# Two graph layers over an 8192 x 8192 adjacency matrix: tile rows stored with the 16 partition groups taking turns

## The chip, the core and the metric

The kernel runs on one core of one Trainium2 chip. The metric is the device time of one execution in microseconds. The kernel before takes 1477.82 us (median of three runs, 1477.13 to 1484.79).

## What is computed

`x` is 8192 x 128 and `adj` is 8192 x 8192, both float32. Cut to what matters:

```python
neigh = adj @ x
x = layernorm(x + x @ W_self.T + neigh @ W_neigh.T + b0)          # layer 0
A = adj + eye; D = A.sum(axis=1); s = D ** -0.5
x = layernorm(x + relu(s[:, None] * A * s[None, :] @ (x @ W1.T + b1)))   # layer 1
```

Layer 1 needs layer 0's rows, and both layers multiply the whole of `adj`, which at 268 MB is far larger than on-chip memory.

## The kernel before

`adj` is cut on the host, outside the measured time, into 16 x 16 tiles of 512 x 512 values, stored transposed: a tile is one contiguous block of 1 MB in HBM, 128 rows of 2048 floats (8 KB), and row p of it belongs to partition p. A tile (i, j) serves output rows 512 i to 512 i + 511 and the 512 columns of block j.

`STEPS` (from `row_steps` and `last_steps`) lists 416 steps, each of which loads one tile. An "F" step multiplies its tile for layer 0 alone. A "D" step multiplies it for layer 0 and for layer 1 (12 matmuls each), which is possible for the columns whose layer 0 rows are finished. An "L" step (late) loads a tile a second time for layer 1. The last 64 steps, "X", load the tiles of the last four column blocks again for layer 1. There are 160 F, 96 D, 96 L and 64 X steps: 512 products of a tile. The first four block rows and the X steps load one tile for each product; in the later rows D and L steps alternate, so that two tiles carry three products.

For each step the work passes through four engines:

- SyncE (SP) issues the load of the tile into `raw`, a ring of `RAW` = 4 buffers (lines 217 to 223). Before the load of step t it waits for `s_lo`, that is until VectorE is done with step t - 4. The first tile comes in four pieces (line 220). In the first 16 steps SP also loads pieces of `x_t` (line 208).
- ScalarE rounds the tile to `a_hi` (fp32r, line 250; for the X steps the target can be `g_hi` memory). It waits for `s_raw`, the landing, and for the free slot of `a_hi`.
- VectorE computes the remainder `a_lo = raw - a_hi` (line 395).
- TensorE multiplies: 8 matmuls of 128 x 512 with `a_hi` (`high`, line 695) and 4 with `a_lo` (`low`, line 701), 12 for each product of a tile.

`a_hi` and `a_lo` have two slots, four in the last stage. The ends of block rows (bias, transpose, layer norm, scaling) run on ScalarE, VectorE and GpSimd some steps later, from the step numbers written in the loops. GpSimd issues all remaining DMAs of 256 KB each on its own queue: it spills layer 0 results and layer 1 partial sums to HBM and reads them back. Queues q1 (SP) and q0 (GpSimd) run on the same 16 DMA engines of the core.

The lines that the change touches are 220 and 223, and the host's line that stores the tiles.

Of the kernel before, what the change touches and what calls it, by code (L numbers as in the profile page):

```python
# [12 lines left out]
P = 128  # L13
F = 128
MB = 512
KC = MB // P
NB = 16
SB = 4
TILE = KC * MB
RAW = 4  # L20
STAGED = 4
LAST = F - 1
EPS = 1e-5
TINY = 1.2e-38
# [42 lines left out]
def two_layers(nc, tiles, x_t, w0_t, w1_t, b0, b1, eye, out):  # L67
# [3 lines left out]
    x1_spill = nc.dram_tensor("x1_spill", (NB, P, MB), fp32, kind="Internal").ap()  # L71
    low_spill = nc.dram_tensor("low_spill", (NB, P, MB), fp32, kind="Internal").ap()
    out_v = out.rearrange("(i c p) f -> i p c f", c=KC, p=P)

    def loads(t):
        return t // RAW + (t % RAW > 0)
# [17 lines left out]
    with ctx:  # L94
        def sb(name, shape, dt=fp32):
            return ctx.enter_context(nc.sbuf_tensor(name, shape, dt))
# [4 lines left out]
        def sem(name):  # L101
            return ctx.enter_context(nc.semaphore(name))
# [10 lines left out]
        raw = sb("raw", [P, RAW * TILE + MB])  # L113
# [37 lines left out]
        def split(home, more, t):  # L151
            if SLOT[t] < 2:
# [22 lines left out]
                                                                "w1_mean_in_psum", "w1_centred"))  # L175
        s_xs = [sem(f"x_staged{n}") for n in range(STAGED)]
        s_zp, s_zh, s_z = sem("z_in_psum"), sem("z_hi_ready"), sem("z_ready")
        s_raw = [sem(f"raw_loaded{n}") for n in range(RAW)]
# [24 lines left out]
        @block.sync  # L203
        def _(sp):
            def load_x(j):
                if j >= STAGED:
                    sp.wait_ge(s_zp, j - STAGED + 1)
                sp.dma_start(staged[j % STAGED], x_t[:, j * MB:(j + 1) * MB]).then_inc(s_xs[j % STAGED], 16)

            sp.dma_start(wn_t[:, :], w0_t[F:2 * F, :]).then_inc(s_wnld, 16)  # L210
            load_x(0)
            for t, (_, row, col) in enumerate(STEPS):
                if 0 < t < NB:
                    load_x(t)
                if t >= RAW:
                    sp.wait_ge(s_lo, t - RAW + 1)
                n = t % RAW
                if t == 0:
                    for c in range(KC):
                        sp.dma_start(raw[:, c * MB:(c + 1) * MB], tiles[0, :, c * MB:(c + 1) * MB]  # L220
                                     ).then_inc(s_chunk[c], 16)
                else:
                    sp.dma_start(raw[:, n * TILE:(n + 1) * TILE], tiles[row * NB + col, :, :]).then_inc(s_raw[n], 16)

            half = KC // 2
            for c in (0, half):
                sp.wait_ge(s_yhalf, c // half + 1)
                sp.dma_start(out_v[NB - 1, :, c:c + half, :], h2[(NB - 1) % 3][:, c:c + half, :]).then_inc(s_ylast, 16)
            for n in range(3):
                sp.wait_ge(s_yst[n], 16 * len(range(n, NB - 1, 3)))  # L230
            sp.wait_ge(s_ylast, 2 * 16)

        @block.scalar
        def _(act):
            def round_z(j):
                act.wait_ge(s_zp, j + 1)
                nc.scalar.activation(z_hi[:, j, :, 0:LAST], ps_z[j % len(ps_z)][:, :, 0:LAST], ACT.Copy
                                     ).then_inc(s_zh, 1)
# [34 lines left out]
            def fetch_h(row):  # L273
                act.wait_ge(s_tr, row + 1)
                if row > 0:
                    act.wait_ge(s_x1, row)
                nc.scalar.activation(h_v[:, :, 0:LAST], tr_v[:, :, 0:LAST], ACT.Copy).then_inc(s_h, 1)

# [58 lines left out]
        def _(dve):  # L337
            def step_done(op, n):
# [4 lines left out]
            dve.wait_ge(s_wnld, 16)  # L343
            nc.vector.tensor_scalar(wn_t[:, 0:LAST], wn_t[:, 0:LAST], wn_t[:, LAST:F], None, ALU.subtract
                                    ).then_inc(s_wn, 1)
            nc.vector.memset(z_hi[:, :, :, LAST:F].bitcast(fp32), 1.0)
            nc.vector.memset(z_lo[:, :, :, LAST:F].bitcast(fp32), 0.0)
            nc.vector.memset(eps[:, :], EPS)
# [3 lines left out]
            def rest_of_z(j):  # L352
                dve.wait_ge(s_zh, j + 1)
                nc.vector.tensor_tensor(z_lo[:, j, :, 0:LAST], ps_z[j % len(ps_z)][:, :, 0:LAST],
                                        z_hi[:, j, :, 0:LAST].bitcast(fp32), ALU.subtract).then_inc(s_z, 1)
# [320 lines left out]
        def _(pe):  # L676
# [6 lines left out]
            def project_x(j):  # L683
                pe.wait_ge(s_xs[j % STAGED], 16 * (j // STAGED + 1))
                if j >= len(ps_z):
                    pe.wait_ge(s_z, j - len(ps_z) + 1)
                for c in range(KC):
                    done = nc.tensor.matmul(ps_z[j % len(ps_z)][:, c, :], staged[j % STAGED][:, c * P:(c + 1) * P],
                                            wn_t[:, :], start=True, stop=True)
                done.then_inc(s_zp, 1)  # L690
# [175 lines left out]
```

## Time and profile before

| | |
|---|---|
| median of three runs | 1477.82 us (1477.13 to 1484.79) |
| the profiled execution, its own time | 1488.24 us |
| its span in the trace | 1486.4 us |
| TensorE busy in it | 1463.4 us |
| bytes moved by the DMA engines | 472.16 MB, mean 318 GB/s |
| granted TensorE clock, mean | 0.998 |

The span runs from the program's first instruction to its last. Busy time of TensorE counts overlapping, pipelined matmuls; it says that some matmul was under way, not that they followed each other at the closest spacing. The profile cuts the span into 40 slices and gives the busy share of each engine and of the DMA engines in each.

### The profile page before, as it was taken

What the parts mean: (1) busy time and instruction counts of PE and PEld (TensorE: products, weight loads), DVE (VectorE), ACT (ScalarE), POOL (GpSimd) and SP (SyncE); (2) the same over time, 40 slices, a digit from 0 to 9 for tenths busy, and PEclk for the clock granted to TensorE, in tenths of its full rate; (3) what the DMA queues carried; (4) which work ended last, traced back from release to release, by engine and by line L of the source; (5) the groups of instructions that cost most, each with busy time, mean ns of one, the idle gap of its engine ahead of it and who ended that gap; (6) DMA issues with size and microseconds to landing.
All of it is one profiled execution on the core that took longest, in us unless ns stands there. A gap on an engine that the chain in (4) does not pass through costs nothing.

```text
span 1486.4 us, 16505 instructions
## 1 busy us (share of the span) xinstructions
PE 1463.4 (98%) x6508; PEld 1193.1 (80%) x6508; DVE 1076.1 (72%) x921; ACT 877.4 (59%) x620; POOL 267.6 (18%) x266
## 2 busy tenths in 40 slices
PE   8999999999999999999999999999999999999997
PEld 6878778888888888887888888888888888777875
DVE  6889887778686757566575765656756755798997
ACT  5667665656565546455464544544544544677885
POOL 0021201202020202020020200200200231363453
PEclk9999999999999999999999999999999999999999
DMA  9999999889898978888797887887887899999995
GB/s 355 348 368 358 366 374 349 328 326 345 318 347 304 349 271 304 300 271 328 271 333 281 290 282 266 294 281 267 295 284 269 292 387 337 339 371 352 373 345 189
DMA packets 74077, 472.16 MB, mean 318 GB/s; under 512 B 8992, under 2 KB 9632, under 8 KB 20880
## 3 DMA queue, kind: packets, MB, share of 16 engines
q1 hardware_dynamic: 63328, 440.76, 80.8%
q0 software_dynamic: 10672, 30.35, 6.4%
q8 instruction: 51, 0.84, 0.2%
q14 instruction: 26, 0.21, 0.0%
HBM read 452.99 MB, written 17.83 MB: 317 GB/s over the span
## 4 chain that ended last, share of the span: by engine, by line
PE 75%; DMA 10%; DVE 8%; ACT 3%; issue 3%; POOL 1%; SPq 0%; DVEq 0%; ACTq 0%
PE acc L695 25%; PE acc L701 13%; PE own L695 12%; PE late L695 12%; DMA raw<-tiles 10%; PE own L701 6%; PE late L701 6%; DVE a_lo L395 4%; DVE g_lo L395 2%; ACT a_hi L250 2%; PE acc L709 1%; ACT g_hi L250 1%; DVE stats L411 1%; POOL shift L626 0%; PE ps_tr L717 0%
## 5 line engine op out<-in xcount | busy, mean ns | idle before, releaser
L395 DVE TENSOR_TENSOR a_lo<-raw,a_hi 128x2048 fp32r<-128x2048 f32 x383 | 875.2, 2289 | 383.7 <-ACT a_hi L250 382.3
L250 ACT ACTIVATE a_hi<-raw 128x2048 fp32r<-128x2048 f32 x383 | 733.8, 1918 | 538.2 <-PE own L695 246.1
L695 PE MATMUL acc<-a_hi,z_lo 128*128 128x512 f32 x1020 | 403.9, 396 | 2.6 <-ACT a_hi L250 2.6
L695 PE MATMUL acc<-a_hi,z_hi 128*128 128x512 f32 x1020 | 397.5, 390 | 0.0
L701 PE MATMUL acc<-a_lo,z_hi 128*128 128x512 f32 x1024 | 276.9, 392 | 2.0 <-DVE a_lo L395 1.7
L701 PEld LDWEIGHTS acc<-a_lo,z_hi 128*128 128x128 f32 x1024 | 189.9, 188 | 49.0 <-DVE a_lo L395 10.5
L695 PEld LDWEIGHTS acc<-a_hi,z_lo 128*128 128x128 f32 x1020 | 191.5, 188 | 45.8 <-ACT a_hi L250 3.6
L695 PEld LDWEIGHTS acc<-a_hi,z_hi 128*128 128x128 f32 x1020 | 191.6, 188 | 40.8 <-issue 1.9
L695 PE MATMUL own<-a_hi,g_lo 128*128 128x512 f32 x428 | 167.1, 390 | 1.2 <-ACT a_hi L250 1.2
L695 PE MATMUL own<-a_hi,g_hi 128*128 128x512 f32 x428 | 166.5, 389 | 0.0
L695 PE MATMUL late<-a_hi,g_lo 128*128 128x512 f32 x384 | 152.8, 398 | 0.0
L695 PE MATMUL late<-a_hi,g_hi 128*128 128x512 f32 x384 | 149.5, 389 | 0.0
L701 PE MATMUL own<-a_lo,g_hi 128*128 128x512 f32 x428 | 114.7, 390 | 0.5 <-DVE a_lo L395 0.5
L701 PE MATMUL late<-a_lo,g_hi 128*128 128x512 f32 x384 | 102.7, 389 | 0.0
L695 PEld LDWEIGHTS own<-a_hi,g_lo 128*128 128x128 f32 x428 | 80.4, 188 | 18.1 <-issue 1.5
L701 PEld LDWEIGHTS own<-a_lo,g_hi 128*128 128x128 f32 x428 | 80.2, 188 | 18.0 <-DVE a_lo L395 1.4
L695 PEld LDWEIGHTS own<-a_hi,g_hi 128*128 128x128 f32 x428 | 80.3, 188 | 16.5
L695 PEld LDWEIGHTS late<-a_hi,g_lo 128*128 128x128 f32 x384 | 72.1, 188 | 16.8 <-issue 1.9
L695 PEld LDWEIGHTS late<-a_hi,g_hi 128*128 128x128 f32 x384 | 72.1, 188 | 16.7 <-issue 1.9
L701 PEld LDWEIGHTS late<-a_lo,g_hi 128*128 128x128 f32 x384 | 72.1, 188 | 15.1
L596 POOL DMA_DIRECT2D low_spill<-raw x20 | 17.6, 878 | 356.7 <-DVE raw L449 356.7
L395 DVE TENSOR_TENSOR g_lo<-raw,g_hi 128x2048 fp32r<-128x2048 f32 x32 | 73.0, 2285 | 6.9 <-ACT g_hi L250 6.8
(147 smaller groups left out, 1024.8 us busy)
## 6 DMA issues: line engine op xcount, KB each, us to landing
raw<-tiles SPq DMA_DIRECT2D x415, 1024.0 KB, 6.6
low_spill<-raw POOLq DMA_DIRECT2D x24, 256.0 KB, 6.1
wide<-x_t POOLq DMA_DIRECT2D x16, 256.0 KB, 7.5
x_spill<-x POOLq DMA_DIRECT2D x16, 256.0 KB, 6.2
z_lo<-low_spill POOLq DMA_DIRECT2D x16, 256.0 KB, 8.4
z_hi<-x_spill POOLq DMA_DIRECT2D x15, 256.0 KB, 6.5
low_spill<-low_own POOLq DMA_DIRECT2D x12, 256.0 KB, 6.0
out<-h POOLq DMA_DIRECT2D x5, 256.0 KB, 6.6
```

The costliest lines, as they stand in the source:

```text
L250: nc.scalar.activation(a_hi_at[t], raw[:, n * TILE:(n + 1) * TILE].rearrange("p (c m) -> p c m", c=KC), ACT.Copy).then_inc(s_hi, 1)
L395: nc.vector.tensor_tensor(a_lo_at[t], raw[:, n * TILE:(n + 1) * TILE].rearrange("p (c m) -> p c m", c=KC), a_hi_at[t].bitcast(fp32), ALU.s ...
L411: done = nc.vector.bn_stats(stats[:, c, :], from_h[:, c, :])
L596: pool.dma_start(low_spill[row, :, :], low_late, accum_op=ALU.add).then_inc(s_latest, 16)
L695: done = nc.tensor.matmul(bank[:, :], part[:, c, :], a_hi_at[t][:, c, :], start=first and c == 0 and part is lo, stop=False)
L701: done = nc.tensor.matmul(bank[:, :], hi[:, c, :], a_lo_at[t][:, c, :], start=False, stop=final and c == KC - 1)
L709: nc.tensor.matmul(acc[row % 2][:, :], ws_t[:, :], wide[:, :], start=False, stop=True).then_inc(s_row, 1)
```

## The change

The host stores each tile as 8 x 16 x 2048: the 128 rows are seen as 16 groups of 8 partitions, and the memory holds first row 0 of every group, then row 1 of every group, and so on. Partition 8 e + i (group e, place i) now stands at row 16 i + e of the tile. The load reads it with a source pattern of three dimensions, `woven`: 16 groups (step 8 KB), 8 places (step 128 KB), 2048 contiguous floats. What lands in each partition of `raw` is the same as before, and so are the bytes and the length of a contiguous row.

```diff
@@ -19,6 +19,7 @@
 TILE = KC * MB
 RAW = 4
 STAGED = 4
+GROUPED = 16
@@ -71,6 +72,10 @@
     out_v = out.rearrange("(i c p) f -> i p c f", c=KC, p=P)
+
+    def woven(n):
+
+        return tiles[n, :, :, :].rearrange("i e f -> e i f")
@@ -217,10 +222,10 @@
                 if t == 0:
                     for c in range(KC):
-                        sp.dma_start(raw[:, c * MB:(c + 1) * MB], tiles[0, :, c * MB:(c + 1) * MB]
+                        sp.dma_start(raw[:, c * MB:(c + 1) * MB], woven(0)[:, :, c * MB:(c + 1) * MB]
                                      ).then_inc(s_chunk[c], 16)
                 else:
-                    sp.dma_start(raw[:, n * TILE:(n + 1) * TILE], tiles[row * NB + col, :, :]).then_inc(s_raw[n], 16)
+                    sp.dma_start(raw[:, n * TILE:(n + 1) * TILE], woven(row * NB + col)).then_inc(s_raw[n], 16)
@@ -848,7 +853,7 @@
     arrays = {
-        "tiles": np.ascontiguousarray(tiles).reshape(nb * nb, P, KC * MB),
+        "tiles": np.ascontiguousarray(tiles.reshape(nb * nb, GROUPED, P // GROUPED, KC * MB).transpose(0, 2, 1, 3)),
```

The order of the instructions on TensorE, VectorE, ScalarE and GpSimd is the same in both programs, with the same waits. On SP the order is the same too, and only the form of the tile loads differs. The start of SP's program before (the sizes are those of the written side, `raw`):

```order
L208 DMA h<-x_t 128x512
L220 DMA raw<-tiles 128x512 x4
L208 DMA x<-x_t 128x512
L223 DMA raw<-tiles 128x2048
L208 DMA low_own<-x_t 128x512
L223 DMA raw<-tiles 128x2048
```

The same place in the changed program, where the written side has a dimension of length 1 more, to go with a source of three dimensions, and the loads of `x_t` are as before:

```order
L213 DMA h<-x_t 128x512
L225 DMA raw<-tiles 128x1x512 x4
L213 DMA x<-x_t 128x512
L228 DMA raw<-tiles 128x1x2048
L213 DMA low_own<-x_t 128x512
L228 DMA raw<-tiles 128x1x2048
```

Nothing moved; 4 loads of a quarter tile and 415 loads of a tile changed their form.

## Rows read from the trace of the kernel before

**Rows 1.** The page: span, busy time of three engines, and slices.
```profile
span 1486.4 us, 16505 instructions
...
PE 1463.4 (98%) x6508; PEld 1193.1 (80%) x6508; DVE 1076.1 (72%) x921; ACT 877.4 (59%) x620; POOL 267.6 (18%) x266
...
DMA  9999999889898978888797887887887899999995
GB/s 355 348 368 358 366 374 349 328 326 345 318 347 304 349 271 304 300 271 328 271 333 281 290 282 266 294 281 267 295 284 269 292 387 337 339 371 352 373 345 189
```

**Rows 2.** Chain that ended last, shares of the span, from the page.
```profile
PE 75%; DMA 10%; DVE 8%; ACT 3%; issue 3%; POOL 1%; SPq 0%; DVEq 0%; ACTq 0%
```

**Rows 3.** Stretches: length, busy PE, PEld, DVE, ACT, POOL, clock, DMA share, GB/s.
```profile
37.00:300.00 263.00, 259.71 (x1164) 210.04 (x1163) 216.86 (x182) 176.08 (x110) 43.42 (x37) 1.00 0.95 357
300.00:1272.00 972.00, 971.61 (x4277) 797.69 (x4276) 648.19 (x458) 519.44 (x300) 122.67 (x132) 1.00 0.85 304
1272.00:1475.00 203.00, 197.25 (x907) 158.61 (x906) 183.48 (x230) 158.51 (x184) 95.11 (x82) 1.00 0.91 342
...
1400.00:1486.00 86.00, 74.57 (x347) 59.95 (x345) 73.92 (x109) 61.17 (x79) 38.69 (x36) 0.97 0.76 284
```

**Rows 4.** Who waited for whom: us in total, times, longest.
```profile
DVE a_lo L395 <- ACT a_hi L250: 382.3, 275, 2.8
...
ACT a_hi L250 <- DMA raw<-tiles: 70.7, 63, 3.9
...
ACT g_hi L250 <- DMA raw<-tiles: 18.6, 20, 2.3
```

**Rows 5.** Two products of a tile on TensorE, from the timeline.
```profile
85.07 0.39 PE L695 MATMUL acc<-a_hi,z_lo 128*128 128x512 f32 x1
...
86.89 1.07 PE L701 MATMUL acc<-a_lo,z_hi 128*128 128x512 f32 x4
87.79 0.39 PE L695 MATMUL acc<-a_hi,z_lo 128*128 128x512 f32 x1
```

**Rows 6.** One pair of a D and an L step, from the chain in order of time.
```profile
1207.41 1.81 PE late L695 x8
...
1215.57 1.81 PE late L695 x8
```

**Rows 7.** Queues: packets, MB, share of 16 engines' span.
```profile
q1 hardware_dynamic: 63328, 440.76, 80.8%
q0 software_dynamic: 10672, 30.35, 6.4%
```

**Rows 8.** Stretches of 5 us, columns as in rows 3.
```profile
105.00:110.00 5.00, 3.77 (x17) 2.80 (x16) 2.19 (x2) 2.26 (x2) 0.00 (x0) 1.00 1.01 418
200.00:205.00 5.00, 4.61 (x20) 3.08 (x18) 3.91 (x2) 3.82 (x2) 0.00 (x0) 1.00 1.00 418
45.00:50.00 5.00, 5.00 (x32) 4.44 (x31) 4.26 (x3) 2.60 (x3) 0.00 (x0) 1.00 0.96 312
250.00:255.00 5.00, 5.00 (x24) 4.14 (x23) 2.43 (x2) 3.40 (x2) 0.00 (x0) 1.00 0.92 298
```

**Rows 9.** The tile loads of line 223: issue time on SP, and landing.
```profile
L223 SPq DMA_DIRECT2D raw<-tiles x415: 327/328/637, 4.0 to 1461.4; - x139
...
DMA to landing us min/median/max: 4.6/6.6/13.2
```

**Rows 10.** What SP waited for before the tile loads.
```profile
SPq L223 <- DVE a_lo L395: 1223.5, 381, 5.5
```

**Rows 11.** The two passes over a tile, from the page: busy, mean ns | idle before.
```profile
L395 DVE TENSOR_TENSOR a_lo<-raw,a_hi 128x2048 fp32r<-128x2048 f32 x383 | 875.2, 2289 | 383.7 <-ACT a_hi L250 382.3
L250 ACT ACTIVATE a_hi<-raw 128x2048 fp32r<-128x2048 f32 x383 | 733.8, 1918 | 538.2 <-PE own L695 246.1
```

## The prediction

> **What bounds the kernel now.** I read the page first. TensorE is busy 98% of a span of 1486.4 us, and the DMA engines 80 to 100% in every slice [rows 1]: two resources lie close together, and the change touches one of them. The chain that ended last gives TensorE 75% and transfers 10% [rows 2]. The stretches tell where each binds. From 300 to 1272 us TensorE is busy 971.61 of 972 us while the DMA engines stand at 0.85. From 37 to 300 us and from 1272 to 1475 us they stand at 0.95 and 0.91, and TensorE has gaps [rows 3]. The waits agree: ScalarE waited 70.7 + 18.6 us for tiles, while SP, which issues them, waited 1223.5 us for VectorE to free a buffer [rows 4, 10].
>
> The reason is a matter of spacing. One product of a tile is 12 matmuls, from 85.07 to 87.79 us: 2.72 us [rows 5]. F and X steps need a tile of 1.049 MB for each product. A pair of a D and an L step takes 1215.57 - 1207.41 = 8.16 us for two tiles, so 4.08 us a tile [rows 6]. The queue q1, which carries the tiles, moves 440.76 MB in 80.8% of the span, 1201 us, so 367 GB/s while it works, 2.86 us a tile [rows 7]. That is more than 2.72 and less than 4.08: tiles bind where one serves one product, TensorE where two serve three.
>
> At their cleanest the DMA engines moved 418 GB/s over 5 us, fully busy, and at their worst 298 and 312 at a share of 0.92 and 0.96 [rows 8]. At 418 GB/s the bytes of q1 would take 1054 us and a tile 2.51 us. So 147 of the 1201 us are packets slower than the clean ones.
>
> **The change, part by part.** Bytes, row length, number of loads, buffers, waits and all other engines' programs stay. Three things change.
>
> *The issue.* 415 loads take SP 328 ns each (median) [rows 9]. What the form with three dimensions costs no row shows. From below: nothing, or the 328 ns less; from above I take 637 ns, the longest in the same row. SP spends most of its time waiting [rows 10] and issues one tile in 2.7 us or more, so it stays hidden behind transfers in flight. Where the queue is short the landing comes up to 0.3 us later. If all 83 waits of ScalarE for tiles (63 + 20) [rows 4] grew by that, it would be 25 us; I put it at 0 in the sum, because in my forecast the queue is never short, and at up to 25 us in the rivals.
>
> *The places read.* The addresses that the 16 engines read at one time may now lie side by side, and the rows of one group lie 128 KB apart in place of 8. The most that better reading can give is the 147 us of slow packets, of which those in the 466 us where tiles bind count: 147 x 466 / 1486 = 46 us, cut off by TensorE, which has only 23 us of idle time in the span (1486.4 - 1463.4) [rows 1]. The worst row, 298 GB/s, would be 3.52 us a tile: in the 466 us, 466 x (3.52 / 2.86 - 1) = +108 us.
>
> *The places written.* A load has to be divided over 16 engines. The written side is 128 partitions, the read side is now 16 groups outermost. A division that both sides allow is one group for each engine: eight neighbouring partitions, one after the other. If the old division gave each engine its own part of on-chip memory, and the new one sends two engines into the same part at the same time while another part is idle, then a pair gets what one engine had. No row shows such sharing; the bounds are arithmetic. Never at the same time: 1.0 times the clean duration. Always: 2.0 times. Engines that start a load together begin with sharing; each slow packet [rows 8] shifts one against the other, and with the shift spread evenly from none to full the mean is 1.5. Since time passes slower while they share, and every fresh start brings them together, I take 1.65, which is nearer to the even spread than to permanent sharing.
>
> In the Trainium skill, "SBUF — State Buffer", section "Door 1: The DMA port swizzle", partitions 0-3 and 32-35 share one of 16 ports and 4-7 and 36-39 another; "DMA: Bandwidth & Descriptors", "The descriptor swizzle", says that in a plain load over 128 partitions an engine takes just the partitions of one port. By these pages groups 0 and 4 would meet at each port, and so on for all pairs. The same section of the Trainium skill's "SBUF — State Buffer" gives 196 GB/s for a load that reaches 8 ports, by which the first term of the sum below would be 440.76 / 0.196 = 2249 us and the whole about 2400 us. Against this stands only that the rows here tell the rate, 418 GB/s, and not which engine writes where.
>
> **The sum.** DMA becomes the bound of the whole kernel, since a tile takes 1.65 x 2.51 = 4.14 us, above 2.72 and just above 4.08. So the time is the work of the queues: 1054 x 1.65 = 1739 us for q1, 6.4% of 1486.4 = 95 us for q0 [rows 7], a third of the 147 us of slow packets, 49 us, since a queue that is never empty starts less often from nothing, and about 20 us at the two ends (4.0 us before the first whole tile is issued, and 25 us less what lies beside it behind the last issue at 1461.4) [rows 9]. That is 1903 us, +28% on the 1488.24 us of the profiled execution. This lies 10.4 us above the median of the runs; taking that off, I forecast **1890 us**. Everything else is covered: TensorE's 1463 us, VectorE's 1076 and ScalarE's 877 [rows 1] each fit into 1890, and a buffer is free 1.92 + 2.29 us after landing [rows 11], so that of four buffers in a round of 4 x 4.14 us two or three stand in the queue.
>
> **The rivals.**
>
> 1. *Sharing, but weak.* The engines slide apart and stay apart, factor 1.3: a tile takes 3.26 us and binds only in the 466 us. With slow packets as now (147 / 416 = 0.35 us a tile) that is 3.61 against 2.86: 466 x 0.26 = +122 us, about 1600 us. It is the lower end of the same mechanism. The upper end, factor 2.0: 2108 + 95 + 49 + 20, less 10, is 2260 us. In that case TensorE would be idle a third of the time; its clock fell to 0.97 where it was busy 74.57 of 86 us [rows 3], so a loss by the clock is possible too and is in the upper tail.
>
> 2. *No sharing; the longer issue or the 128 KB step costs a little.* Place: the landings in the 466 us. Price: between 0 and 25 us for the issue and up to 108 for reading; about 1500 us. For it: the tiles bind there already, so each 1% on them costs nearly 5 us. In the Trainium skill, "DMA: Bandwidth & Descriptors", "Latency and other measured facts", steps of large powers of two between partitions read slower, 207 against 214 GB/s at 512 KB. By that 3% the time would be about 1490; 128 KB is less, and no row shows a step of this size in a tile.
>
> 3. *Faster.* Neighbouring addresses read at one time remove slow packets, and each engine has its own target as before. Place: the same 466 us. It decides as soon as a tile comes in less than 2.86 us, and ends when it reaches 2.72, where TensorE binds: 466 x (1 - 2.72 / 2.86) = 23 us, which is also TensorE's idle time. So 1455 us at best, 1463 with two thirds of it. For it: the clean 418 GB/s exists [rows 8]. Against it: nothing in the rows says that the slow packets come from the addresses.
>
> 4. *Nothing.* The change does not do what it says: the engines did not stand in lockstep before, or the generator of the transfers divides them as before, and the order in memory does not matter. 1478 us.
>
> **How the numbers follow.** Sharing, with a factor of 1.3 or more, has 0.76, because the read side's outermost count went from 128 to 16 and the division must follow it. Rival 2 has 0.10, rival 3 0.08, rival 4 0.06. Of no change (less than 0.5%, about what a measurement of this kernel can tell) I count rival 4 and a part of rival 2: 0.07. Slower 0.85, faster 0.08. The range: rivals 3 and 4 and a little of rival 2 lie below 1500, about 0.15; above 2200 lies about 0.05. So 1500 to 2200 us; within the sharing case alone, 1600 to 2200.
>
> **What would show it.** In the changed profile: the DMA engines at 9 in all slices with 250 GB/s or so in place of 318; ScalarE's wait for tiles some 400 us in place of 89; SP's loads landing after 10 us or more in place of 6.6; TensorE busy 75 to 80%. The step on the issue is right if line 228 takes 328 to 637 ns and SP's waits stay. The forecast is wrong if any 5 us stretch of back-to-back tile loads shows more than 400 GB/s regularly, or if 300 to 1272 us keeps its length. A factor far from 1.65 with the rest as said would be a wrong size, not a wrong mechanism.

## The result and the profile after

The changed kernel takes 1873.84 us (median of four runs, 1845.46 to 1904.02) against 1479.87 us before (1477.13 to 1484.79). It is 1.252 times as long, interval 1.248 to 1.256. Its executions lie 3% apart, and this ratio is formed over the two shorter ones (1845.46 and 1861.22 us), since the two longer ones count as slow; the medians over all four give 1.266. The profiled execution is one of the longer two: 1886.46 us, with a span of 1884.7 us. The forecast was 1890 us, the range 1500 to 2200 us.

The page after, with the lines that answer to [rows 1], [rows 2] and [rows 7]:

```profile
span 1884.7 us, 16505 instructions
...
PE 1606.2 (85%) x6508; PEld 1182.6 (63%) x6508; DVE 1085.1 (58%) x921; ACT 878.6 (47%) x620; POOL 189.5 (10%) x266
...
DMA  9999999999999999999999999999999999999996
GB/s 221 225 234 241 247 243 250 242 246 248 263 278 279 260 270 263 235 236 258 261 269 259 264 272 255 252 274 258 239 239 250 252 257 263 252 254 252 248 248 166
DMA packets 74077, 472.16 MB, mean 251 GB/s; under 512 B 8992, under 2 KB 9632, under 8 KB 20880
...
q1 hardware_dynamic: 63328, 440.76, 93.9%
q0 software_dynamic: 10672, 30.35, 6.4%
...
DMA 74%; DVE 13%; ACT 10%; PE 2%; issue 1%; SPq 0%; POOL 0%; DVEq 0%; ACTq 0%
```

Packets and bytes are the same to the last one: 63328 on q1, 440.76 MB. The mean over the span is 251 in place of 318 GB/s. The packets of q1 took 93.9% of 1884.7 us, 1770 us, in place of 1201. That is 249 GB/s while it works, in place of 367, and 1.68 times the 1054 us of the clean rate. The DMA engines are at 9 in every slice but the last, and the chain went from 10% transfers to 74%. The same stretches as in [rows 3] and, last, the first of [rows 8] (length, busy PE, PEld, DVE, ACT, POOL, clock, DMA share, GB/s):

```profile
37.00:300.00 263.00, 199.79 (x768) 134.57 (x766) 146.71 (x127) 116.08 (x75) 14.23 (x23) 0.97 1.02 239
300.00:1272.00 972.00, 876.57 (x3598) 657.51 (x3598) 570.74 (x414) 456.94 (x267) 72.93 (x95) 1.00 1.02 259
...
105.00:110.00 5.00, 4.55 (x16) 2.44 (x14) 2.29 (x1) 2.45 (x2) 0.00 (x0) 1.00 1.01 234
```

In 105 to 110 us the transfers are back to back as before, and the rate is 234 in place of 418 GB/s. From 300 to 1272 us TensorE ran 3598 matmuls in place of 4277: the stretch that TensorE had bound is bound by transfers too. Waits, and the tile loads at the line that was 223 (answering to [rows 4], [rows 10] and [rows 9]):

```profile
ACT a_hi L255 <- DMA raw<-tiles: 811.8, 346, 4.5
DVE a_lo L400 <- ACT a_hi L255: 667.0, 348, 4.2
...
SPq L228 <- DVE a_lo L400: 1492.0, 381, 10.2
```

```profile
L228 SPq DMA_DIRECT2D raw<-tiles x415: 536/537/642, 4.9 to 1854.2; - x139
...
DMA to landing us min/median/max: 8.7/13.2/23.4
```

In the median an issue takes SP 537 ns in place of 328, and a load lands after 13.2 us in place of 6.6. The chain in order of time (start, us, what) shows the new loop of a buffer: rounded, subtracted, loaded again. A round takes 18 us, in which each of the four buffers passes one tile, 4.5 us a tile in this stretch:

```profile
104.12 13.60 DMA raw<-tiles
...
117.75 1.92 ACT a_hi L255
...
119.69 2.31 DVE a_lo L400
...
122.02 13.95 DMA raw<-tiles
```

### The profile page after: what moved, and what is told of

Read it like the earlier page. It is cut to its first block, busy times and chain, and to the rows that moved or that the text cites. A ratio compares the mean times of both kernels' runs of the same rounds, so it can differ in the third digit from the quotient of the medians.

```text
span 1884.7 us, 16505 instructions
## 1 busy us (share of the span) xinstructions
PE 1606.2 (85%) x6508; PEld 1182.6 (63%) x6508; DVE 1085.1 (58%) x921; ACT 878.6 (47%) x620; POOL 189.5 (10%) x266
## 3 DMA queue, kind: packets, MB, share of 16 engines
q1 hardware_dynamic: 63328, 440.76, 93.9%
q0 software_dynamic: 10672, 30.35, 6.4%
## 4 chain that ended last, share of the span: by engine, by line
DMA 74%; DVE 13%; ACT 10%; PE 2%; issue 1%; SPq 0%; POOL 0%; DVEq 0%; ACTq 0%
DMA raw<-tiles 74%; DVE a_lo L400 12%; ACT a_hi L255 10%; DVE g_lo L400 1%; PE acc L700 1%; ACT g_hi L255 0%; PE late L700 0%; PE own L700 0%; PE acc L706 0%; PE own L706 0%; SPq L225 0%; SPq L213 0%; PE late L706 0%; SPq L228 0%; POOL rstd L636 0%
## 5 line engine op out<-in xcount | busy, mean ns | idle before, releaser
L255 ACT ACTIVATE a_hi<-raw 128x2048 fp32r<-128x2048 f32 x383 | 733.3, 1915 | 908.6 <-DMA raw<-tiles 811.8
L700 PE MATMUL acc<-a_hi,z_lo 128*128 128x512 f32 x1020 | 431.0, 423 | 128.3 <-ACT a_hi L255 127.7
L700 PE MATMUL acc<-a_hi,z_hi 128*128 128x512 f32 x1020 | 408.3, 400 | 0.0
L700 PEld LDWEIGHTS acc<-a_hi,z_lo 128*128 128x128 f32 x1020 | 196.4, 193 | 243.1 <-ACT a_hi L255 199.0
L706 PE MATMUL acc<-a_lo,z_hi 128*128 128x512 f32 x1024 | 293.1, 408 | 37.8 <-DVE a_lo L400 37.4
L706 PEld LDWEIGHTS acc<-a_lo,z_hi 128*128 128x128 f32 x1024 | 183.7, 190 | 125.2 <-DVE a_lo L400 92.7
L700 PEld LDWEIGHTS acc<-a_hi,z_hi 128*128 128x128 f32 x1020 | 197.2, 193 | 36.3 <-issue 0.5
L255 ACT ACTIVATE g_hi<-raw 128x2048 fp32r<-128x2048 f32 x32 | 61.2, 1913 | 65.7 <-DMA raw<-tiles 62.2
## 6 DMA issues: line engine op xcount, KB each, us to landing
raw<-tiles SPq DMA_DIRECT2D x415, 1024.0 KB, 13.2
```

The lines of the kernel that those rows point to most:

```text
L255: nc.scalar.activation(a_hi_at[t], raw[:, n * TILE:(n + 1) * TILE].rearrange("p (c m) -> p c m", c=KC), ACT.Copy).then_inc(s_hi, 1)
L700: done = nc.tensor.matmul(bank[:, :], part[:, c, :], a_hi_at[t][:, c, :], start=first and c == 0 and part is lo, stop=False)
L706: done = nc.tensor.matmul(bank[:, :], hi[:, c, :], a_lo_at[t][:, c, :], start=False, stop=final and c == KC - 1)
```

## Experiments

Three theories stood after the result. **S, sharing**: the form of the source pattern sets which engine gets which partitions, and with 16 groups two engines meet at one target. **R, reads**: rows 128 KB apart, or 16 engines in one 128 KB region, are slow. **I, issue**: the 537 ns cost the time.

### The form without the order, the order without the form

`e2_form_only` keeps the pattern of 16 groups, with the groups one behind the other and 1 KB unused behind each, so that it cannot be folded into 128 rows (shown without the host's line, which adds the 1 KB):

```diff
-        return tiles[n, :, :, :].rearrange("i e f -> e i f")
+        return tiles[n, :, 0:P // GROUPED * TILE].rearrange("e (i f) -> e i f", f=TILE)
```

> The form of the changed kernel (source of 16 groups x 8 places) with the memory of the kernel before: the groups stand one behind the other again, with 1 KB of unused space behind each, so that the pattern cannot be folded into 128 rows. Theory S (two engines meet at one target, because each engine gets one group of eight partitions): the places read do not matter, so this stays where the change is, 1840 to 1910 us, q1 near 250 GB/s while it works. Theory R (reads of rows 128 KB apart, or all engines in one 128 KB region, are slow): back to the kernel before, 1475 to 1500 us. Theory I (the issue of 537 ns in place of 328 costs the time): stays slow, about 1870 us, since the form is the same.

`e1_groups_of_four` is the changed kernel with `GROUPED = 32` in place of 16: 32 groups of four partitions, memory woven.

> The change with 32 groups of four partitions in place of 16 of eight; rows of the groups still stand in turn, now 256 KB apart within a group, and the source keeps three dimensions. Theory S: 32 groups over 16 engines can be divided so that each engine gets two groups of four that lie in one target, as in the plain load; then the rate is back and the time is 1465 to 1500 us. If the engines take groups 2e and 2e + 1 instead, it stays at 1870. Theory R: slow, 1870 us or more, since the step is twice as long. Theory I: slow, about 1870 us, as the issue is the same.

`e4_groups_of_four_plain_memory` is e2 with `GROUPED = 32`: a source of three dimensions, with the unused 1 KB behind each group.

> 32 groups of four, standing one behind the other with 1 KB unused behind each: neither the order in memory nor the division of the changed kernel, only a source of three dimensions. Theory S: 1475 to 1500 us; against e1 it tells what the order in memory alone does, and against the kernel before what the longer issue alone does, at most 25 us. Theory R: as before, 1475 to 1500. Theory I: about 1870 us.

`e3_rows_128KB_apart` is the kernel before with the 16 tiles of a block row woven in memory, so that neighbouring rows of a tile lie 128 KB apart (shown with one of its lines):

```diff
-sp.dma_start(raw[:, n * TILE:(n + 1) * TILE], tiles[row * NB + col, :, :])
+sp.dma_start(raw[:, n * TILE:(n + 1) * TILE], tiles[row, :, col, :])
```

> The plain load of the kernel before (128 rows of 8 KB, issue of 328 ns) from a memory in which the 16 tiles of a block row are woven: neighbouring partitions of a tile lie 128 KB apart. Theory S: within 2% of the kernel before, 1470 to 1510 us. Theory R: slow, 1600 to 1900 us. Theory I: as the kernel before. The Trainium skill, 'DMA: Bandwidth & Descriptors', 'Latency and other measured facts', has 207 against 214 GB/s for steps of 512 KB, by which it would be some 1490 us at most.

Measured, each against the kernel before on the same chip:

| | median us | ratio, interval | SP issue, median |
|---|---|---|---|
| e2, 16 groups, memory plain | 1874.91 | 1.266 (1.260 to 1.272) | 536 ns |
| e1, 32 groups, memory woven | 1485.72 | 1.0025 (1.0012 to 1.0037) | 535 ns |
| e4, 32 groups, memory plain | 1488.88 | 1.0041 (1.0028 to 1.0054) | 535 ns |
| e3, 128 rows, 128 KB apart | 1481.42 | 0.9996 (0.998 to 1.001) | 328 ns |

The queue line of the page of e2, then that of e1:

```profile
q1 hardware_dynamic: 63328, 440.76, 93.9%
```

```profile
q1 hardware_dynamic: 63328, 440.76, 80.3%
```

S alone fits all four. The whole loss is in e2, which reads memory as before; e1 has the change's idea in memory and steps twice as long, and loses nothing. R falls with e1, e2 and e3. I falls with e1 and e4, which issue as slowly; what the form costs in itself is 0.25 to 0.41%, 4 to 6 us, and both intervals lie above 1. The order in memory does nothing that can be told: the ratios of e1 and e4 lie 0.16% apart and their intervals overlap. That e2 has a ratio 1% above that of the changed kernel is not explained; executions of that kernel lie 3% apart.

The traces do not name the engine that carries a packet. That an engine gets one group of eight partitions, and which engines meet, is therefore a reading that fits these runs, and not seen.

### Loads alone

`m1_loads_alone` leaves out both graph layers, as do all runs whose names begin with m. Each of these runs was executed once. Its seven stages differ in one line each:

```python
sp.dma_start(raw[:, at(n)], tiles[t, :, :])          # plain: stages 1 and 4
sp.dma_start(raw[:, at(n)], woven(t, 16))            # 2 and 5; 3 with 32
sp.dma_start(raw[0:64, at(n)], tiles[t, 0:64, :])    # 6
sp.dma_start(raw[32:96, at(n)], tiles[t, 0:64, :])   # 7
```

> No graph layer at all, only loads from one core with nothing beside them: x goes to memory on chip and out again, and between the two stand seven stages of tile loads, each on its own function. (1) 32 plain loads of 128 rows, four in flight; (2) 64 loads in the changed form, 16 groups of eight; (3) 32 in the form with 32 groups of four; (4) 16 plain loads one at a time; (5) 16 of the changed form one at a time; (6) 32 loads of 64 rows (512 KB) into partitions 0 to 63; (7) the same into partitions 32 to 95. Theory S: stage 1 and 3 at 400 to 425 GB/s; stage 2 at 230 to 270; stage 5, where all engines start together each time, is close to factor 2, so that a load takes 2.3 to 2.6 us longer than in stage 4. If the shared thing is a place on chip that a partition number belongs to, so that 0-31 and 32-63 share places and 64-95 do not, stage 7 runs at 390 to 425 GB/s and stage 6 at about half, 200 to 215. Theory C (the sharing came from other work of the kernel, the passes of ScalarE and VectorE over the same buffers): stage 2 as fast as stage 1. Theory G (a pattern of 16 groups makes fewer engines work, not sharing): stage 2 shows packets as short as stage 1, about 309 ns for 8 KB, and a DMA share near one half. The Trainium skill, 'SBUF — State Buffer', 'Door 1: The DMA port swizzle', has 0-63 on eight of 16 ports, which is the case of stage 6.

Stretches inside stages 1, 2, 3, 5, 6 and 7, in this order (length, busy POOL, clock, DMA share, GB/s of all queues):

```profile
25.00:90.00 65.00, 0.00 (x0) 1.00 1.01 423
110.00:390.00 280.00, 0.00 (x0) 1.00 1.01 216
420.00:485.00 65.00, 0.00 (x0) 1.00 1.01 423
575.00:680.00 105.00, 0.00 (x0) 1.00 0.64 147
695.00:765.00 70.00, 0.00 (x0) 1.00 1.01 204
775.00:815.00 40.00, 0.00 (x0) 1.00 0.97 375
```

With nothing beside the loads the changed form runs at 216 against 423 GB/s: factor 1.96, for 280 us without a drift. That is below the 230 to 270 GB/s expected: alone, the loads share nearly all the time. All 16 engines are busy all the time (share 1.01), so G falls, and no other work is needed for it, so C falls. Loaded one at a time, a tile landed after 7.0 us in place of 4.8 us (medians), 2.2 us more, just under the 2.3 to 2.6 expected. Stages 6 and 7 have the plain form, the same rows and 16 busy engines, and differ only in the partitions written: 0 to 63 at 204, 32 to 95 at 375 GB/s (somewhat under the 390 expected, at a share of 0.97). So the thing shared belongs to the place on chip. That partitions 0-31 and 32-63 have the same ones fits both stages, though no run loaded 0-31 alone. The Trainium skill, "SBUF — State Buffer", section "Door 1: The DMA port swizzle", says so with its ports, eight for 0-63; by that, the trace agrees.

### Late loads only, F and X loads only

Both take the changed form for some kinds of step and the plain one, from a second copy of the tiles, for the rest (`WOVEN` is "L" in d1 and "FX" in d2; shown without the host's lines):

```diff
-                else:
+                elif kind in WOVEN:
                     sp.dma_start(raw[:, n * TILE:(n + 1) * TILE], woven(row * NB + col)).then_inc(s_raw[n], 16)
+                else:
+                    sp.dma_start(raw[:, n * TILE:(n + 1) * TILE], plain[row * NB + col, :, :]).then_inc(s_raw[n], 16)
```

> The changed form and memory for the 96 L loads alone; all other loads plain, from a second copy of the tiles. Theory S with slack: the L loads stand in pairs with D loads, where TensorE needs 8.16 us for two tiles; 2.86 + 4.2 is 7.1 us, so nearly nothing shows, 1480 to 1520 us. Theory P (each load in the changed form costs the same wherever it stands, 391 us / 416): 1568 us.

> The changed form and memory for the 160 F and 64 X loads alone; D and L loads plain. Theory S with slack: these are the loads of which each feeds one product of 2.72 us; the 128 of the first four block rows and of the last stage cost some 1.4 us each, 180 us, and the bursts of four to eight F loads at the head of the 12 later block rows some 8 us a row, 100 us: 1720 to 1790 us. Theory P: 1688 us.

d2 took 1762.48 us (1742.75 to 1792.84), ratio 1.186 (1.178 to 1.193), as S had it; the 1688 us of P lie below all its executions. d1 took 1603.61 us (1576.27 to 1606.56; three of the four from 1601.35 up), above both theories: the slack was not enough. The stretch 300 to 1272 us of d1:

```profile
300.00:1272.00 972.00, 910.42 (x3888) 722.53 (x3888) 595.89 (x428) 477.85 (x278) 106.11 (x100) 0.99 0.96 271
```

The DMA share went from 0.85 to 0.96 and matmuls from 4277 to 3888. A price of 1.68 for a changed load was too low here; `m4_what_shifts_them`, below, has a better one.

### Moving the engines of a pair against each other

If two engines meet because both write four packets into one place and then four into the next, a delay of one of them must end it. `m2_shift_the_pairs` is loads alone, in the changed form, with two transfers from HBM to HBM put between them. They have 4 and 12 rows of 32 KB, and the trace has 4 and then 12 packets of 32 KB for them, so at most 4 and 12 engines carry them. That these are the first ones is an assumption of the theory:

```python
sp.dma_start(spare[0:4, 0:PUSH], rows[240:244, 0:PUSH])      # after 24 loads
sp.dma_start(spare[0:12, 0:PUSH], rows[240:252, 0:PUSH])     # after 48
```

> Loads alone again, no graph layer, all in the changed form (16 groups of eight), four in flight without a break. After 24 loads a transfer from HBM to HBM on the first 4 engines alone (four pieces of 32 KB) pushes them back by about four packets of 8 KB; after 24 more loads a second one on the first 12 engines. Theory S: two engines that meet (0 and 4, 1 and 5, and so on) write four packets into one place and four into the next, so a shift by four packets ends the meeting and stays. First 24 loads: 214 GB/s, packets 613 ns. Next 24: the pairs among engines 0 to 7 are free, those among 8 to 15 are not, so each load is still as slow as its slowest engine, 214 GB/s, but the mean packet falls to some 450 ns and the DMA share to 0.75 or so. Last 48: all pairs free, 390 to 425 GB/s at packets near 310 ns. If the reads or the form itself were slow, all three are at 214 GB/s.

Before the first, between the two, and twice after the second (columns as for m1):

```profile
30.00:120.00 90.00, 0.00 (x0) 1.00 1.01 220
140.00:235.00 95.00, 0.00 (x0) 1.00 1.01 229
260.00:320.00 60.00, 0.00 (x0) 1.00 1.02 319
330.00:400.00 70.00, 0.00 (x0) 1.00 1.01 315
```

The same loads went from 220 to 319 GB/s and stayed near it (315) until the stream ended, some 150 us later. The form, the reads and the number of engines are the same in all rows: the rate hangs on the timing of the engines against each other, and a shift stays. Two parts of the forecast missed. The rate was 319 in place of 390 or more. And after the first transfer alone, which by the theory frees the pairs among eight engines and leaves these idle for part of the time, the share stayed at 1.01 in place of 0.75 and the rate rose only to 229. So which engines form the pairs, and whether it is pairs, stays open.

`m3_how_far_shifted` varies the length of the two transfers, which here follow each other at once:

> Loads alone, all in the changed form, four stages from an empty queue; in each 8 loads, then the two transfers on the first 4 and the first 12 engines back to back, then 24 loads without a break. The pieces are 12, 28, 48 and 60 KB; in the run before 32 KB took 1.37 us, so 43 ns a KB, and a packet alone 0.31 us: shifts of 1.7, 3.9, 6.6 and 8.3 packets. Theory S is periodic: with a shift of d packets (d up to 4) a pass over eight packets takes 16 - 2 d packet times, and beyond four it climbs again, back to 16 at eight. So 267, 410, 255 and 220 GB/s. Theory W (what the transfers do is to wake the engines or to spread them once, and more is as good or better): 12 KB little, and 28, 48 and 60 KB equal or rising.

After 12, 28, 48 and 60 KB:

```profile
70.00:160.00 90.00, 0.00 (x0) 1.00 1.01 228
220.00:290.00 70.00, 0.00 (x0) 1.00 1.01 288
350.00:410.00 60.00, 0.00 (x0) 1.00 1.01 302
480.00:560.00 80.00, 0.00 (x0) 1.00 1.02 246
```

228, 288, with the 319 of m2 at 32 KB, then 302 and 246: up and down again. W excludes that, and a meeting that comes round again has this shape. The sizes forecast from a period of eight packets (267, 410, 255, 220) did not come: the peak stands later and lower, and how the shift adds up is open.

`k5_shift_in_the_kernel` puts the two transfers of 32 KB into the changed kernel, behind steps 20 and 26.

> The changed kernel with the same two transfers once, behind the tile loads of steps 20 and 26. Theory S with restarts: the shift frees the pairs only until a queue runs empty; then all engines start the next load together and meet again. So the tile loads are faster for some tens of us after it, and the whole stays within 3% of the changed kernel, 1810 to 1900 us. Against it: if a shift stays for good, the kernel comes near the one before, 1480 to 1550 us.

It took 1887.23 us, 1.274 (1.270 to 1.278) times the kernel before: nothing won, within the 1810 to 1900 us forecast, though above the 1874 us of the changed kernel and not below. Faster loads for some tens of us were forecast too. SP issued the two transfers at 110.2 and 135.6 us. A stretch before both and one after both, in the changed kernel and then in k5 (columns as in [rows 3]):

```profile
85.00:110.00 25.00, 18.63 (x79) 12.42 (x77) 12.66 (x8) 10.62 (x8) 0.00 (x0) 1.00 1.02 232
165.00:225.00 60.00, 47.05 (x174) 30.28 (x172) 35.42 (x30) 27.33 (x17) 4.42 (x7) 0.99 1.01 240
```

```profile
85.00:110.00 25.00, 19.69 (x84) 14.21 (x83) 13.25 (x8) 11.44 (x9) 0.00 (x0) 0.93 1.02 245
165.00:225.00 60.00, 48.86 (x181) 30.99 (x179) 36.34 (x31) 29.06 (x18) 4.05 (x7) 1.00 1.01 259
```

k5 was ahead by 13 GB/s before the first transfer, where the two programs are still the same, and by 19 after the second. There is no jump like that from 220 to 319. So these two transfers changed next to nothing in the kernel; whether a shift did not come about there, or came and was undone by restarts, the run does not tell. The engines stand at a share of 1.01 to 1.02 in all four stretches, and no queue that ran empty is seen in them.

### Why 1.68 in the kernel and 1.96 alone

> Loads alone, three stages. (1) 32 loads in the changed form: 214 to 220 GB/s. (2) 64 of them while GpSimd loads pieces of 256 KB over its own queue, one after the other: if the other queue is what shifts the engines of a pair in the kernel, the packets of 8 KB fall from 600 ns to some 500 within 100 us, as they do in the changed kernel; if it is not, they stay at 600 and only the bytes are shared. (3) 48 loads, plain and changed form in turn, as D and L loads stand in the run with late loads only: if the plain loads keep the engines as they are, each changed load costs factor 2, so a pair takes 2.5 + 4.9 = 7.4 us, 283 GB/s, and 96 of them cost 2.4 us more than plain each, which is what that run needs to explain its 110 us (826 us of transfers in 972 us leave 146 us of room); with 1.68 a pair would take 6.7 us, 313 GB/s, and the room would nearly do.

Stretches in its three stages, in order:

```profile
25.00:165.00 140.00, 0.00 (x0) 1.00 1.02 216
250.00:480.00 230.00, 8.60 (x16) 1.00 1.02 226
510.00:675.00 165.00, 0.00 (x0) 1.00 1.01 283
```

The rate counts the bytes of both queues. The queues in the second stretch, 250 to 480 us (packets, MB, share of 16 engines):

```profile
q1 hardware_dynamic: 6517, 47.43, 93.4%
q0 software_dynamic: 1360, 4.46, 8.2%
```

The tiles alone are 47.43 MB in 230 us, 206 GB/s, fewer than the 216 with nothing beside them. How far the sharing goes is better read from the packets of 8 KB of the tile loads, whose mean duration in the traces is 313 ns for the plain loads of m1, 614 here in the first stage and 592 in the second. So loads on the other queue hardly change the sharing. Plain and changed loads in turn ran at 283 GB/s, 7.4 us a pair. If a plain one takes its 2.5 us there, 4.9 us are left for the changed one, factor 2. With that price d1 comes out nearer: 96 loads x 2.4 us = 230 us, less 146 us of room, is 84 us, 1562 us; the 1576 to 1607 us are 1 to 3% above that.

> Loads alone, all in the changed form, three stages: (1) 33 loads with three in flight, (2) 32 with two in flight, (3) 64 with four in flight while GpSimd stores pieces of 256 KB from memory on chip to HBM, one after the other. In the changed kernel the packets fell from 583 ns in the first 100 us to 500 to 540 later; the loads of the other queue alone gave 592. If a short queue is the cause (a leading engine has to wait for the next load), stage 1 or 2 shows packets of 540 ns or less. If the stores are, stage 3 does. If neither, all three stay between 590 and 615 ns, at 215 GB/s or somewhat less with two in flight, and the cause lies in something that only the kernel has: the passes of ScalarE, VectorE and TensorE beside the loads, or loads that are issued at uneven times.

Three in flight, two in flight, and four beside stores from the chip to HBM, then the queues in the last of these stretches:

```profile
25.00:160.00 135.00, 0.00 (x0) 1.00 1.01 219
190.00:330.00 140.00, 0.00 (x0) 1.00 1.02 218
360.00:600.00 240.00, 12.47 (x23) 1.00 1.02 253
```

```profile
q1 hardware_dynamic: 7468, 54.41, 91.8%
q0 software_dynamic: 1920, 6.29, 9.8%
```

A short queue changes nothing: packets of 8 KB take 604 and 609 ns. Stores do, though less than the 253 says, since their own 6.29 MB, 26 GB/s, are in it. The tiles alone are 54.41 MB in 240 us, 227 GB/s in place of 219, 4% more. Their packets fell to 529 ns, near the 524 of the changed kernel; a good part of the time won goes to the stores.

Stores are not all of it. The changed kernel issues its first one, of `x_spill`, at 146.6 us, and just before that it is already faster than the loads alone:

```profile
110.00:146.00 36.00, 28.89 (x102) 20.26 (x102) 22.40 (x29) 16.76 (x12) 4.34 (x7) 0.91 1.01 234
```

That is 234 GB/s, with packets of 565 ns and only 0.07 MB on q0. And over the whole span q0 moves 30.35 MB in 1884.7 us, loads and stores together, 16 GB/s in place of the 26 GB/s of stores in m5. So stores can shorten the packets, and something else in the kernel does so too. What it is, and how much each of the two does, is open; no run of the kernel was made without stores.

## Why the prediction was right, and where it was not

- **What bounds**: as read. In the 466 us where each tile feeds one product, transfers bound already; at 4.5 us a tile they bound the middle as well.
- **The issue**: forecast 328 to 637 ns, measured 537. Forecast at 0 us because it hides behind the queue; in the changed kernel the DMA engines stand at a share of 1.02, so they do not wait for it. Where the queue runs short, as at the old rate, e1 and e4 put 4 to 6 us on it, within the 25. SP's waits for VectorE, which were to stay, grew from 1223.5 to 1492.0 us, as each round of a buffer is longer.
- **The places read**: bounds of -23 and +108 us. Nothing: e3 at 0.9996, e1 and e4 0.16% apart. The rival of a long step falls. The Trainium skill, "DMA: Bandwidth & Descriptors", section "Latency and other measured facts", has a small loss for copies between HBM tensors at a step of 512 KB, 207 GB/s where the full rate is 214; at 128 KB no run here shows one, nor at the 256 KB of e1.
- **The places written**: the term 1739 + 49 = 1788 us for q1 measured 1770. The mechanism was right: the form alone brings the loss (e2), and what is shared belongs to the partitions written (m1). The reason for the number was not, and that 1.65 lies so near to 1.68 is luck. I let slow packets spread the engines evenly between factors 1 and 2. Alone they stay at 1.96 for 280 us. Stores bring the packets of 8 KB down to 529 / 313 = 1.69 times the plain ones, but the kernel is below 1.96 before its first store (565 / 313 = 1.81), by something that is not known. At 1.96 the term would be 2066 us, some 300 us more: the reasoning left that much open.
- **q0**: 95 us forecast, 6.4% of 1884.7 = 121 measured: its packets took longer too, for the same 30.35 MB. That they wait at the same places is likely and not shown. This and the q1 term missed in opposite directions.
- **ScalarE's wait** for tiles was forecast at some 400 us and is 811.8 us before `a_hi` alone. I had set it to the growth of the span and forgot that ScalarE, at 878.6 us busy, waits for something in the other 1000 us anyway: in the kernel before, mostly for TensorE.
- **TensorE** 75 to 80% busy was forecast; it reads 85%. The same 6508 matmuls count 1606.2 us busy in place of 1463.4; why, no run was made to tell. The granted clock is 0.983 in the mean in place of 0.998, and 0.97 in the mean from 37 to 300 us, where TensorE is busy 199.79 of 263 us: it does not bind there.
- **The rival that would be faster** had no ground: the order read gives nothing, as e1 and e3 lie within 0.3% of the kernel before, and in m1 423 GB/s are reached in either order.

## What to carry to other kernels

The written side of a load can stay the same to the byte and the load still halve its rate. The reading that fits all runs here is that the outermost count of the source decides how partitions are dealt to the engines. When a source pattern gets a new outer dimension, compare GB/s in a stretch of back-to-back loads with that of the plain form, before anything else; here one group size, 32 of four in place of 16 of eight, separates 423 from 216 GB/s. And a rate measured with the loads alone is not the rate in a kernel, in this case for the better.

## What was not expected of the hardware

- Loads that share keep sharing, 216 GB/s for 280 us, and two transfers of 4 and 12 packets, each of which took 1.2 to 1.4 us, lift the rate to 319 GB/s, for the 150 us that the stream still lasted.
- Stores beside the changed loads shorten the loads' packets of 8 KB from 604 to 529 ns; the tiles themselves arrive only 4% faster (227 against 219 GB/s). Loads beside them shorten the packets barely (614 to 592 ns), and the tiles arrive more slowly (206 against 216 GB/s).
- SP needs 535 to 537 ns to issue a load of 1 MB whose source has three dimensions, with 16 groups or 32, and 328 ns for the plain one.
